# Third cycle computed as A1 + g2*(Z - g1*Y), with the next block's layer two moved between layers three and four

## What was changed

Cycle two's tiles go into eight buffers of their own, `A1`, and the gelus read them there. Cycle three needs two DVE operations per tile (`g2*z`, then `+ A1`) where it had three, and the two coefficient tiles `al2` and `be2` are gone; in exchange `second_product` turns Z in place into Z - g1\*Y, two operations per tile, five tiles of it after cycle two and the other three between the tiles of cycle three. Layer two of the next block's first cycle is issued between layers three and four of the third cycle, and its gelus ahead of that cycle's tanh. The fillers stand at other places, four after layer four of the second cycle becoming two, and evictions are issued behind the gelus of their neighbourhood. Three `final_a` come after the gelus of layer three in cycle three.

```diff
-    tmv = [at("tmv%d" % i, 512, F32, o) for i, o in enumerate((205056, 207104, 30720))]
+    tmv = [at("tmv%d" % i, 512, F32, o) for i, o in enumerate((207104, 30720))]
+    A1 = [at("A1%d" % i, 512, F32, o) for i, o in enumerate(
+        (18944, 20992, 23040, 25088, 27136, 61440, 63488, 205056))]
     G = [at("G%d" % i, 1536, F32, 49152 + 6144 * i) for i in range(2)]
-    al2 = at("al2", 512, F32, 61440)
-    be2 = at("be2", 512, F32, 63488)
...
             if n > 0:
-                layer2(q, range(8))
                 for i in f[0:1]:
                     dense(i)
                 layer3(q)
@@ -433,28 +432,43 @@
                 dense(f[4])
                 dense(f[5])
                 f = f[6:]
-            layer2(q + 1, range(0, 4))
+            layer2(q + 1, range(0, 2))
             for i in f[0:1]:
                 dense(i)
-            layer2(q + 1, range(4, 8))
+            layer2(q + 1, range(2, 5))
             for i in f[1:2]:
                 dense(i)
-            layer3(q + 1)
+            layer2(q + 1, range(5, 8))
             for i in f[2:3]:
                 dense(i)
+            layer3(q + 1)
+            for i in f[3:4]:
+                dense(i)
             layer4(q + 1)
-            gap = 4 if n > 0 else 2
-            for i in f[3:3 + gap]:
+            for i in f[4:6]:
                 dense(i)
-            f = f[3 + gap:]
-            for j in range(4):
+            f = f[6:]
+            for j in range(3):
                 layer2(q + 2, range(2 * j, 2 * j + 2))
                 for i in f[j:j + 1]:
                     dense(i)
-            for i in f[4:5]:
-                dense(i)
+            if n > 0:
+                layer2(q + 2, range(6, 7))
+                for i in f[3:4]:
+                    dense(i)
+                layer2(q + 2, range(7, 8))
+                for i in f[4:5]:
+                    dense(i)
+            else:
+                layer2(q + 2, range(6, 8))
+                dense(f[3])
             layer3(q + 2)
+            if n + 1 < NB:
+                layer2(q + 3, range(8))
             layer4(q + 2)
+            if n > 0:
+                for i in f[5:6]:
+                    dense(i)
...
             if q >= 2:
                 a.wait_ge(sL2, q - 1)
-            a.activation(h1[q % 2][:, k * 512:(k + 1) * 512], tmp[k % 4][:, :],
-                         AF.Gelu, bias=pk[:, B1C + k:B1C + k + 1]).then_inc(sHB, 1)
+            src = A1[k] if c == 1 else tmp[k % 4]
+            a.activation(h1[q % 2][:, k * 512:(k + 1) * 512], src[:, :], AF.Gelu, bias=pk[:, B1C + k:B1C + k + 1]).then_inc(sHB, 1)
...
-            gelu2(q)
+            more = n + 1 < NB
...
                 tanh(q)
-                for i in f[2:3]:
-                    evict(i)
-                gelu_next(q + 1, 0)
-                for i in f[3:4]:
-                    evict(i)
-                f = f[4:]
+                f = f[2:]
             else:
+                gelu2(q)
...
                 a.activation(gth[:, :], TB[:, 0:2], AF.Tanh, bias=cc[:, 1:2], scale=0.5).then_inc(sGA, 1)
-                evict(f[4])
-                gelu_next(q + 1, 0)
-                evict(f[5])
-                f = f[6:]
-            for k in range(1, 6):
+                f = f[4:]
+            gelu_next(q + 1, 0)
+            for i in f[0:1]:
+                evict(i)
+            gelu_next(q + 1, 1)
+            for i in f[1:2]:
+                evict(i)
+            gelu_next(q + 1, 2)
+            gelu_next(q + 1, 3)
+            gelu_next(q + 1, 4)
+            for i in f[2:3]:
+                evict(i)
+            for k in range(5, 8):
                 gelu_next(q + 1, k)
+            for i in f[3:4]:
+                evict(i)
+            gelu2(q + 1)
+            for i in f[4:5]:
+                evict(i)
+            gelu3(q + 1)
+            for i in f[5:6]:
+                evict(i)
+            tanh(q + 1)
+            if more:
+                gelu_first(n + 1, 0)
+                gelu_first(n + 1, 1)
+            gelu_next(q + 2, 0)
+            for i in f[6:7]:
+                evict(i)
+            gelu_next(q + 2, 1)
+            if more:
+                gelu_first(n + 1, 2)
+            for i in f[7:8]:
+                evict(i)
+            f = f[8:]
+            gelu_next(q + 2, 2)
+            if more:
+                gelu_first(n + 1, 3)
+            gelu_next(q + 2, 3)
+            if more:
+                gelu_first(n + 1, 4)
+            gelu_next(q + 2, 4)
             for i in f[0:1]:
                 evict(i)
-            gelu_next(q + 1, 6)
-            gelu_next(q + 1, 7)
-            gelu2(q + 1)
-            for j in prev[0:1]:
+            if more:
+                gelu_first(n + 1, 5)
+            gelu_next(q + 2, 5)
+            if more:
+                gelu_first(n + 1, 6)
+            gelu_next(q + 2, 6)
+            for i in f[1:2]:
+                evict(i)
+            if more:
+                gelu_first(n + 1, 7)
+            gelu_next(q + 2, 7)
+            for i in f[2:3]:
+                evict(i)
+            if n > 0:
+                for i in f[3:4]:
+                    evict(i)
+                f = f[4:]
+            else:
+                f = f[3:]
+            gelu2(q + 2)
+            for i in f[0:1]:
+                evict(i)
+            gelu3(q + 2)
+            for j in prev[0:3]:
+                final_a(j)
+            if more:
+                gelu2(q + 3)
+            tanh(q + 2)
+            for j in prev[3:4]:
                 final_a(j)
             for i in f[1:2]:
                 evict(i)
-            gelu3(q + 1)
-            for i in f[2:3]:
-                evict(i)
-            tanh(q + 1)
-            gap = 4 if n > 0 else 2
-            g, f = f[3:3 + gap], f[3 + gap:]
-            for j in prev[1:2]:
-                final_a(j)
-            for i in g[0:1]:
-                evict(i)
-            for j in prev[2:3]:
-                final_a(j)
-            for i in g[1:-1]:
-                evict(i)
-            gelu_next(q + 2, 0)
-            gelu_next(q + 2, 1)
-            if gap > 1:
-                for i in g[-1:]:
-                    evict(i)
-            for k in range(2, 8):
-                if n + 1 < NB and k % 2 == 0:
-                    gelu_first(n + 1, k // 2 - 1)
-                gelu_next(q + 2, k)
-                if k % 2 == 1:
-                    for i in f[k // 2 - 1: k // 2]:
-                        evict(i)
-            for i in f[3:4]:
-                evict(i)
-            gelu2(q + 2)
-            for i in f[4:5]:
-                evict(i)
-            for j in prev[3:4]:
-                final_a(j)
-            gelu3(q + 2)
-            tanh(q + 2)
-            if n + 1 < NB:
-                for k in range(3, 8):
-                    gelu_first(n + 1, k)
...
         def cycle_two(n):
             g1 = G[n % 2][:, 0:512]
             y, z = yY[n % 2], zZ[n % 2]
-            u0 = 16 * n
             v.wait_ge(sG, 3 * n + 1)
             v.wait_ge(sEV, EVN[IDX[("Z", n, 7)]])
+            if n >= 1:
+                v.wait_ge(sHB, 16 * n)
             for k in range(9):
                 if k < 8:
-                    if u0 + k >= 4:
-                        v.wait_ge(sHB, u0 + k - 3)
+                    if k >= 4:
+                        v.wait_ge(sA, 16 * n + k - 3)
                     v.tensor_tensor(tmp[k % 4][:, :], z[:, k * 512:(k + 1) * 512], g1, ALU.mult).then_inc(sM, 1)
                 if k >= 1:
                     v.wait_ge(sM, 16 * n + k)
-                    v.tensor_tensor(tmp[(k - 1) % 4][:, :], tmp[(k - 1) % 4][:, :],
+                    v.tensor_tensor(A1[k - 1][:, :], tmp[(k - 1) % 4][:, :],
                                     y[:, (k - 1) * 512:k * 512], ALU.add).then_inc(sA, 1)
 
+        def second_product(n, ks):
+            g1 = G[n % 2][:, 0:512]
+            y, z = yY[n % 2], zZ[n % 2]
+            for k in list(ks) + [ks[-1] + 1]:
+                if k in ks:
+                    if 8 * n + k >= 2:
+                        v.wait_ge(sB, 8 * n + k - 1)
+                    v.tensor_tensor(tmv[k % 2][:, :], y[:, k * 512:(k + 1) * 512], g1, ALU.mult).then_inc(sMB, 1)
+                if k - 1 in ks:
+                    v.wait_ge(sMB, 8 * n + k)
+                    v.wait_ge(sM, 16 * n + 8)
+                    v.tensor_tensor(z[:, (k - 1) * 512:k * 512], z[:, (k - 1) * 512:k * 512],
+                                    tmv[(k - 1) % 2][:, :], ALU.subtract).then_inc(sB, 1)
+
         def cycle_three(n):
-            g1, g2 = G[n % 2][:, 0:512], G[n % 2][:, 512:1024]
-            y, z = yY[n % 2], zZ[n % 2]
+            g2 = G[n % 2][:, 512:1024]
+            z = zZ[n % 2]
             u0 = 16 * n + 8
             v.wait_ge(sG, 3 * n + 2)
-            v.scalar_tensor_tensor(al2[:, :], g1, -1.0, g2, ALU.mult, ALU.mult).then_inc(sAB, 1)
-            v.tensor_tensor(be2[:, :], g1, g2, ALU.add).then_inc(sAB, 1)
-            v.wait_ge(sAB, 3 * n + 1)
```

(59 more changed lines are left out.)

## The program it belongs to

```python
def _coupling_net(h):                 # 1024 -> 1024 -> 512 -> 256 -> 1
    h = _gelu(h @ w1 + b1)
    h = _gelu(h @ w2 + b2)
    h = _gelu(h @ w3 + b3)
    return jax.nn.sigmoid(h @ w4 + b4)

out = x
for _ in range(3):
    tf = _coupling_net(out)
    combined = 0.7 * gf + 0.3 * tf    # gf: one number per sequence, from the mean of x
    coupling = 0.1 + adaptive_range * (combined - 0.5) * 2.0
    out = out + coupling * _twist(out)   # _twist applied twice gives -1
x = _layernorm(x + out)
```

## The kernel as it stood

| what | value |
|---|---|
| median, lowest of three runs | 1299.99 us, 1297.28 us |
| profiled execution: its time, its span | 1299.0 us, 1297.4 us |
| busy share of the span: PE, ACT, DVE, POOL | 83%, 59%, 50%, 8% |
| 1055 to 1120 us, about one block: PE, ACT, DVE busy, granted clock | 58.94, 43.25, 33.43 us, 0.97 |
| 1250 to 1297 us, the end: PE, ACT, DVE busy, granted clock | 11.94, 16.46, 20.25 us, 0.68 |
| chain that ended last: PE, ACT, DMA, DVE | 57%, 12%, 10%, 8% |

### Profiler output for the unedited kernel

The page is one execution under the profiler, slowest core; times in us unless marked ns, Lnnn a source line. Parts: engine busy times, 40 slices in busy tenths (PEclk is TensorE's granted clock), DMA queues, the critical chain, the costliest instruction groups (busy, mean ns, idle before and its releaser), DMA issues.

```text
span 1297.4 us, 22140 instructions; the slowest of 8 cores (1281.4 to 1297.4 us)
## 1 busy us (share of the span) xinstructions
PE 1081.1 (83%) x5914; PEld 529.2 (41%) x5914; DVE 654.8 (50%) x1176; ACT 766.1 (59%) x2065; POOL 108.2 (8%) x381
## 2 busy tenths in 40 slices
PE   0367999999999999999968788998989898989750
PEld 0123555545555555555534433343334343434210
DVE  0000566666665666666646637273737373636362
ACT  0122766657657666667746555676767676767552
POOL 1000000000000000000010000303020202020201
PEclk9778999999999999999979889999999999999885
DMA  9954657667565665648792120304141414121214
GB/s 157 164 100 84 86 143 158 134 163 112 133 121 129 175 131 133 139 112 198 145 206 82 57 66 0 83 33 130 38 126 39 125 44 120 48 83 52 80 65 147
DMA packets 190487, 140.92 MB, mean 109 GB/s; under 512 B 134664, under 2 KB 163592, under 8 KB 188432
## 3 DMA queue, kind: packets, MB, share of 16 engines
q1 hardware_dynamic: 187424, 117.58, 36.7%
q0 software_dynamic: 2944, 21.92, 9.9%
HBM read 94.24 MB, written 50.38 MB: 111 GB/s over the span
## 4 chain that ended last, share of the span: by engine, by line
PE 57%; ACT 12%; issue 10%; DMA 10%; DVE 8%; SPq 1%; DVEq 1%; ACTq 0%; POOLq 0%; POOL 0%
PE D L318 35%; PE S L340 6%; DMA v_scr<-Vs 5%; PE S L237 3%; PE AV L340 3%; PE T L340 3%; DMA KX<-Ks 2%; ACT h L543 2%; PE AV L265 2%; DMA wv<-wv 2%; ACT Pe L467 2%; ACT h L551 1%; DVE tmp L794 1%; PE T L250 1%; ACT h L535 1%
## 5 line engine op out<-in xcount | busy, mean ns | idle before, releaser
L467 ACT ACTIVATE Pe<-S,nm 128x128 bf16<-128x128 f32 x512 | 181.3, 369 | 140.4 <-DVE nm L695 140.1
L318 PE MATMUL D<-xT,w 128*128 128x512 bf16 x768 | 187.2, 382 | 0.1
L318 PE MATMUL D<-wv,xT 128*128 128x512 bf16 x512 | 125.9, 394 | 53.9 <-DMA wv<-wv 29.4
L340 PE MATMUL S<-h,w 128*128 128x512 bf16 x384 | 121.9, 401 | 39.0 <-ACT h L535 38.8
L695 DVE TENSOR_REDUCE nm<-S 128x4 f32<-128x512 f32 x128 | 88.0, 687 | 130.1 <-PE S L237 128.3
L318 PE MATMUL D<-wfc,attT 128*128 128x512 bf16 x512 | 128.9, 398 | 15.6 <-DVE attT L714 15.6
L714 DVE CAST attT<-AV 64x256 bf16<-64x256 f32 x128 | 53.5, 418 | 171.9 <-ACT attT L509 170.7
L535 ACT ACTIVATE h<-tmp,pk_sb 128x512 bf16<-128x512 f32 x128 | 90.5, 719 | 68.2 <-DVE tmp L799 39.2
L318 PE MATMUL D<-xT,wq 128*128 128x512 bf16 x512 | 122.5, 385 | 6.5 <-ACT Vs L479 6.5
L318 PE MATMUL D<-xT,wk 128*128 128x512 bf16 x512 | 119.7, 379 | 0.0
L318 PEld LDWEIGHTS D<-xT,w 128*128 128x128 bf16 x768 | 74.9, 98 | 89.4 <-issue 2.5
(11 more groups left out here) (128 smaller groups left out, 1648.3 us busy)
## 6 DMA issues: line engine op xcount, KB each, us to landing
xr<-xr SPq DMA_DIRECT2D x32, 512.0 KB, 4.8
s_scr<-s SPq DMA_DIRECT2D x32, 512.0 KB, 3.1
sL<-s_scr SPq DMA_DIRECT2D x32, 512.0 KB, 5.2
out<-oT SPq DMA_DIRECT2D x32, 384.0 KB, 2.6
xT<-xT POOLq DMA_DIRECT2D x8, 1024.0 KB, 10.9
v_scr<-Vs SPq DMA_DIRECT2D x128, 64.0 KB
V<-v_scr SPq DMA_DIRECT2D x128, 64.0 KB
QX<-Qs SPq DMA_DIRECT2D x32, 256.0 KB, 5.0
```

The costliest lines, as they stand in the source:

```text
L318: mm = te.matmul(out, l, r, start=(k == 0), stop=(k == 7))
L340: mm = te.matmul(L2B[m][:, :], w2[:, k * 512 + m * 128: k * 512 + m * 128 + 128], h1[q % 2][:, k * 512:(k + 1) * 512], start=(k == 0), sto ...
L467: ins = a.activation(Pe[u % 2][:, g * 128:(g + 1) * 128], S[u % 2][:, g * 128:(g + 1) * 128], AF.Exp, bias=nm[:, j:j + 1], scale=1.0, accu ...
```

## On the chip

The kernel needs nearly the same time, 0.41% less.

Over 20 runs each, the changed kernel took 1296.78 us in the median (lowest 1290.77) and the kernel before 1302.01 us (lowest 1296.06); the ratio is 0.9959, interval 0.9941 to 0.9976. In some executions of either kernel the cores of one die show a lower granted clock and the time is longer (1368.08 us in one of the changed kernel's 20); ratios and comparisons leave these out. So the change is faster, by some 5 us, where 20 us were forecast. The changed kernel's profiled execution took 1293.6 us, its slowest core, core 3, 1292.0 us.

A forecast was written before the change was run, and what follows sets the result against it. TensorE was taken to bound the full blocks. Net gains of 2 to 3 us per block over seven blocks and 2 to 4 us in the last made about 20 us less: 1280 us, between 1258 and 1300.

The forecast's parts named there:

- The step that failed: Last block: its chain has no fillers, so the change was to gain 2 to 4 us there.
- the seven blocks that were put at 2 to 3 us each: Blocks before the last: net gain of 2 to 3 us per block after the cycle-three loss.
- Filling the wait ahead of the third layer four: Next block's layer two fills the 2.45 us wait and saves the slow matmuls behind it: about 4 us per block.
- The loss in cycle three: Second products between cycle three's first tiles space tiles 1 to 3 some 2.5 us apart: about 2.5 us per block lost.
- Cycle two: A1 frees the product buffers and an eviction (0.47 us) leaves the chain: about 1 us gained per block.
- layer two's waits of 3.9 us per full block: TensorE waits of layer two for gelus, taken as 23.2/6 = 3.9 us in each of six full blocks.
- The way to the other side: Second products each wait 0.46 us, TensorE stops three times per cycle, its clock falls: about 4 us per block more, 1308 us.

## Afterwards

### Why the direction was right and the size wrong

**The main cause.** The change won 17.3 us from the first coupling to the last layer four (491.3 to 474.0 us) and gave 10.0 us of them back right behind it: from the start of the last layer four to the transfer that hands over the last couplings, 12.2 us pass where 2.2 us did. The rest of the program is 0.7 us longer, so from the first coupling to the end 6.6 us were won in all. The end of the program hangs on this transfer, since the coefficients of the last block and its output are computed from it. In the last block the final scalings of the block before had been in gaps of ScalarE earlier in the block; the change put three of them between the last layer four's gelus and its tanh, and the fourth behind the tanh. This was shown from both sides. With the last block's final scalings alone moved back into earlier gaps, those 12.2 us were 2.2 us on every core and the sum from the first coupling to the end fell by 9.3 us (1291.33 us, 0.9855 of the kernel before). With the final scalings alone put late in the kernel before, the 2.2 us became 12.3 and 12.5 us on two occasions. The time of the slowest core became 1.24% longer on one of these and not measurably longer on the other; the median span of all cores became 12 and 7 us longer. What differs lies ahead of the first coupling, and why it does stays unexplained.

**The step that failed.** The forecast reckoned the last block as 2 to 4 us of gain, "whose chain has no fillers". It priced the chain of the cycles, which ends with the last layer four, and not what the diff had moved behind it in the order of ScalarE, VectorE and SyncE, which it put at nothing. For that chain it was right: from the last block's first to its third layer four 44.2 us passed where 46.2 us did, 2.0 us less. Behind it, 10.0 us were lost: on core 3 the tanh came 3.2 us later behind layer four than before, the coupling another 0.7 us and its transfer another 6.0 us. In a full block TensorE has 32 matmuls of the next block's layer two to do while ScalarE does the moved final scalings: from 843 to 1190 us, over more than five blocks, TensorE of core 3 waited for layer two's gelus and beside them only 3.7 us, for evictions; layer four did not wait at all. The last block has no next layer two. This could have been read from the diff and the profile: three final scalings of two operations at 0.8 us (the mean of these operations was 0.82 us before) ahead of the tanh, and the transfer of the couplings behind the stores in SyncE's program.

**The loop was about right as a sum.** The forecast was 20 us less in all, which its terms put wholly into the stretch from the first coupling to the last layer four; that stretch won 17.3 us, some 15 us of it in the seven blocks that were put at 2 to 3 us each. Term by term:

- Filling the wait ahead of the third layer four with the next block's layer two was put at 4 us per block. With layer two alone put back, the loop took 491.0 us, so the move is worth 17 us, 2.4 us per block. The forecast took all of the 2.45 us stop and its slow matmuls for this term, and all of it did go with the change; but with layer two back in its old place the stop was 1.56 us and the matmuls behind it ran at full speed. The rest goes, by ScalarE's order, to a final scaling that stood ahead of the gelus and was moved too; this was not tested alone. (The 1.06 us that two slow matmuls were said to take compare with 0.59 us at full speed; the 0.43 us set against them are the distance from one pair to the next.)
- The loss in cycle three was put at 2.5 us per block, because a second product stands between the first tiles. Tiles came 2.67 us apart, and layer two's waits in this cycle went from 1.48 us (0.70 and 0.78) to 4.55 us (1.25, 1.65 and 1.65) in the blocks compared, 3.1 us more. With all second products made ahead of cycle three the loop shrank by 25.9 us, 3.2 us per block, the last one included. So the loss was named rightly and put a little low, and it is the largest that the change carries. All parts of the change other than the layer-two move together come to nothing in the loop (491.3 us before, 491.0 us with layer two put back), this loss among them.
- Cycle two was put at 1 us. TensorE's waits in it, up to and with those of its layer four, went in one block of core 3 from 2.44 us (1.32, three times 0.18, and 0.58 for layer four) to 1.49 us (1.31 and 0.18): 0.95 us, as forecast. From layer four to layer four the cycle became 0.3 us longer (20.9 to 21.2 us), with one filler of 1.73 us more in it.

One reading that the forecast began with is too high: layer two's waits of 3.9 us per full block come from 400 us that reach into the last block, where a single wait took 4.71 of the 23.2 us. Its sum doesn't use them.

**The way to the other side.** As the strongest reason for a longer time it was said that each second product might wait 0.46 us for the operation just before it, and that TensorE's clock would fall in the stops. The wait is there but measures 0.17 us. The clock did fall in some blocks: in one, behind stops of 1.25 and 1.64 us, the granted clock was 0.58 over 4 us and matmuls took 0.63 us where 0.38 is usual; in the next one, with stops as long, it did not. It cost nothing there, since VectorE sets the pace: from the second cycle's layer four to the third's, 33.16 us passed in the first of these blocks and 33.15 us in another one of the same core that kept a granted clock of 1.00. The most that such a stretch came to in any full block of the eight cores was 34.2 us, on two cores, 1.0 us more.

### What to carry to other kernels

When a diff moves work behind the critical chain of a pipelined loop, cost it once in a full iteration and once in the last, where there is nothing left to hide it: here the same placement left layer four without a wait in the full blocks and cost 10 us in the last. Follow the in-order queue of every engine up to the program's end, the one that issues transfers too: a result that is ready can wait behind a store that is not. And work that prepares a later chain belongs into the idle time ahead of that chain, not between its first links: VectorE had 4.07 us idle there in a block, and using them was worth 25.9 us over eight blocks.

### What the runs showed of the hardware that had not been expected

**GpSimd's small operations take two to three times as long while VectorE works.** GpSimd's coefficient operations on 128x4 tiles (tensor_tensor, all but one that is longer in either case) took 0.40 to 0.65 us each while VectorE made cycle two's tiles and second products, and about 0.20 us once it was idle. In the changed kernel's last block, VectorE's last two subtractions for the second products start at 1222.87 us and end at 1224.16; its next operation starts at 1226.73. GpSimd on core 3:

```profile
1219.56 0.65 POOL L970 TENSOR_TENSOR ctmp<-ctmp 128x4 f32<-128x4 f32 x1
...
1222.96 0.65 POOL L977 TENSOR_TENSOR ctmp<-ctmp 128x4 f32<-128x4 f32 x1
...
1224.72 0.20 POOL L985 TENSOR_TENSOR ctmp<-coef 128x4 f32<-128x4 f32 x1
1224.87 0.20 POOL L986 TENSOR_TENSOR ctmp<-coef 128x4 f32<-128x4 f32 x1
```

The whole computation took 16.1 us there (1210.38 to 1226.43) and 8.6 us for the last block, with VectorE idle (1268.56 to 1277.17). This has a consequence: the final scalings of the block before can't start ahead of these coefficients, which bounds how early in the last block they can be put. With the final scalings moved to earlier gaps, ScalarE waited 0.93 us for the coefficients at the first one. The Trainium skill, page "SBUF — State Buffer", section "Who interferes with whom", states that a VectorE instruction with two SBUF inputs contends with a GpSimd instruction that reads SBUF; the trace agrees, with 0.65 against 0.20 us: VectorE's operations there are tensor_tensor with both inputs in SBUF.

**A transfer waits in its issuer's order.** The couplings were complete at 1256.43 us and their transfer was issued at 1262.60, 0.16 us after the store ahead of it in SyncE's program. The Trainium skill, page "DMA: Bandwidth & Descriptors", section "Anatomy of one DMA — SWDGE (gpsimd) path", says in its account of a transfer issued by GpSimd that a wait on a semaphore happens on the issuing sequencer, before dispatch; the trace, where SyncE issues, agrees, with these 6.2 us.

**The same program starts its second part at different times.** The first coupling began between 757 and 786 us, over cores and runs, with the same attention part in front of it, while the loop behind it agreed to 0.7 us between the cores of the kernel before, and to 1.2 us between seven of the eight cores with the change. Differences of a few us in a kernel of this kind are read from stretches of all cores; the time of the slowest core hides them.
